# Eight constant TensorE products in the wait for a triangular solve

## What was changed

In each block that attends, TensorE runs eight constant products of 512 columns into bank 0. They stand behind the waits for the turned keys, the first query weighing and two zeroed buffers, and ahead of the first product of the joins.

```diff
 SPLIT = C // 2
+
+HELD_IN_SOLVE = 8
...
                     pe.wait_ge(kt_ready, H1)
                     pe.wait_ge(pm_ready, 1)
                     pe.wait_ge(p1_zeroed, 1)
                     pe.wait_ge(th_zeroed, 1)
+                    for _ in range(HELD_IN_SOLVE):
+                        occupy(p[0])
                     for kind, i, g in JOIN_ORDER:
                         if (kind, i, g) == (PART, TO_32, 1):
                             pe.wait_ge(pm_ready, 4)
```

## What the kernel has to compute

```python
x = x + delta_layer(layernorm(x))          # x: (4, 1024, 128)
for i in range(6):
    x = attn_layer(shift_tokens(x), ...) + x
    x = ffn_layer(shift_tokens(x), ...) + x

# delta_layer, per head (6 heads, key width 128, value width 32), token by token:
S = S * exp(g_t)
u = (v_t - k_t @ S) * b_t
S = S + outer(k_t, u)
o_t = q_t @ S
```

## Baseline

| | before |
|---|---|
| median of 3 runs (lowest to highest) | 852.5 us (850.96 to 853.05) |
| the profiled execution's own time | 855.0 us |
| its span on the slowest core (core 4) | 853.2 us |
| spans of the eight cores | 845.5 to 853.2 us |
| mean granted clock of TensorE, eight cores | 0.924 to 0.934 |
| TensorE matmul busy | 771.0 us (90%) |
| VectorE busy | 661.1 us (77%) |
| ScalarE busy | 549.0 us (64%) |
| GpSimd busy | 484.1 us (57%) |

### Profiler output for the unedited kernel

How to read it: one execution, slowest core, us unless ns; L and a number is a source line. 1 busy time by engine, 2 the same in 40 slices (tenths; PEclk the granted TensorE clock), 3 DMA queues, 4 the chain that set the end, 5 groups by cost and what they waited for, 6 DMA issues and landing times. The chain is left out here.

```text
span 853.2 us, 23742 instructions; the slowest of 8 cores (845.5 to 853.2 us)
## 1 busy us (share of the span) xinstructions
PE 771.0 (90%) x8877; PEld 573.6 (67%) x8877; DVE 661.1 (77%) x1359; ACT 549.0 (64%) x1165; POOL 484.1 (57%) x557
## 2 busy tenths in 40 slices
PE   3786599989679988999999999999999999999986
PEld 1465485556568635777777777777777777777775
DVE  1747743766863459999999999999999999999963
ACT  2556342546353246678777877788777877787764
POOL 2561502464340259867776777677776777666630
PEclk9978568678858999999999999999999999999999
DMA  4002100001100442253225322532244222222220
GB/s 100 1 1 48 30 2 1 1 0 38 30 13 12 154 154 63 66 187 71 71 58 169 91 67 61 157 102 66 62 133 126 63 65 60 69 58 71 52 52 17
DMA packets 57186, 56.38 MB, mean 66 GB/s; under 512 B 22896, under 2 KB 55408, under 8 KB 56304
## 3 DMA queue, kind: packets, MB, share of 16 engines
q1 hardware_dynamic: 57072, 54.86, 24.3%
HBM read 21.10 MB, written 1.90 MB: 27 GB/s over the span
## 5 line engine op out<-in xcount | busy, mean ns | idle before, releaser
L1955 POOL TENSOR_TENSOR turn<-turn,rs 128x512 f32<-128x512 f32 x120 | 124.2, 1047 | 85.3 <-ACT rs L1846 85.3
L1946 POOL TENSOR_TENSOR turn<-prod 128x512 f32<-128x512 f32 x120 | 153.1, 1276 | 6.7 <-DVE prod L2015 6.7
L2015 DVE TENSOR_TENSOR prod<-banks,tt_tabs 128x1024 f32<-128x1024 f32 x120 | 146.2, 1222 | 9.1 <-issue 4.4
L1651 PE MATMUL banks<-w2s,y 128*128 128x512 f32 x240 | 122.9, 593 | 0.0
L1975 POOL TENSOR_TENSOR sqh<-sq 128x256 f32<-128x256 f32 x120 | 86.6, 728 | 53.6 <-ACT sq L1822 53.6
L1669 PE MATMUL banks<-msk,turn 128*128 128x128 f32 x480 | 74.8, 278 | 5.0 <-DVE at_kx L2045 4.1
L1822 ACT ACTIVATE sq<-banks 128x512 f32<-128x512 f32 x120 | 69.9, 583 | 3.7 <-DVE prod L2015 3.6
L1709 PE MATMUL banks<-pre_v,pt 128*32 128x130 f32 x1920 | 66.4, 277 | 0.0
L1669 PEld LDWEIGHTS banks<-msk,turn 128*128 128x128 f32 x480 | 53.0, 141 | 17.4 <-issue 13.0
L1688 PE MATMUL banks<-at_kx,qt 128*32 128x128 f32 x1920 | 63.4, 272 | 0.0
L1651 PE MATMUL banks<-act_room,y 128*128 128x512 f32 x120 | 61.5, 597 | 0.6 <-ACT v_tok L1835 0.3
(11 more groups left out here) (242 smaller groups left out, 1797.6 us busy)
## 6 DMA issues: line engine op xcount, KB each, us to landing
pre_v<-v_tok SPq DMA_DIRECT2D x360, 65.0 KB, 2.1
w2s<-in_weights SPq DMA_DIRECT2D x4, 2713.5 KB, 11.7
pre_v<-v_tok SPq DMA_DIRECT2D x236, 32.5 KB, 1.9
act_room<-in_weights SPq DMA_DIRECT2D x1, 2713.5 KB, 12.6
act_room<-in_weights SPq DMA_DIRECT2D x1, 2048.0 KB, 8.0
w1s<-in_w SPq DMA_DIRECT2D x1, 966.0 KB, 8.4
lower<-pre_v SPq DMA_DIRECT2D x12, 64.0 KB, 1.8
sub_a<-lower SPq DMA_DIRECT2D x4, 192.0 KB, 2.8
```

The source lines that it names most:

```text
L1651: pe.matmul(a_bank(n), shifted(y, t), w[t // MT % WSLOTS][:, at:at + 512], start=True, stop=True).then_inc(proj_done, 1)
L1946: gp.tensor_tensor(turn[:, r % ROTS, :, :].rearrange(halves, s=2), prod[:, r % 2, 0, :, :].rearrange(halves, s=2), prod[:, r % 2, 1, :, :] ...
L1955: gp.tensor_tensor(turn[:, r % ROTS, :, :], turn[:, r % ROTS, :, :], along(rs[:, s % 2, kind, :], DH), ALU.mult).then_inc(rot_done, 1)
L2015: v.tensor_tensor(prod[:, r % 2, :, :, :], a_bank(n).rearrange("p (h d) -> p h d", h=HU).unsqueeze(1) .to_broadcast([P, 2, HU, DH]), tabs[ ...
```

## Timing with the edit

Change in run time: -0.43%.

| | before | after |
|---|---|---|
| median time | 853.05 us | 849.8 us (848.05 to 850.24) |
| ratio, 95% interval | | 0.9957 (0.9941 to 0.9973) |
| the profiled execution's own time, span | 855.0, 853.2 us | 849.51, 847.7 us |
| spans of the eight cores | 845.5 to 853.2 us | 839.9 to 847.7 us |
| mean granted clock, eight cores | 0.924 to 0.934 | 0.944 to 0.951 |

The medians are those of five runs each, the three of before that were shown first among them; the ratio leaves out one disturbed run of before (943.23 us). By the ratio the change made the kernel 3.7 us faster (0.43% of 853), by the medians 3.3, where 853.5 us had been forecast.

The account below looks back on a forecast made before the run. The prediction took TensorE's wait for VectorE's triangular solve, and the clock falling in it, as what the change acts on; 852.5 us plus 0.5 us lost in each of two blocks gave 853.5 us, range 842 to 857.

Parts of the forecast that it names:

- The cost of the products: In each attending block's wait for the solve: eight constant products at about 1.0 us each, about 8.0 us.
- this late start: First joins of the first block: constant products end at 92.6, 2.1 us after 90.52; about as late in the second.
- The clock in the joins: First block's joins: clock's fall moves from 88 to about 97 us, rise stays; first group's pieces give back 1 to 2 us.
- The forecast loss of 0.5 us a block: Each attending block: late start less what the pieces give back leaves 0 to 1 us, 0.5 in the middle.
- the other way: Joins of both blocks: clock stays up, saving 6 us each, 12 in all, for 840.5 us; faster overall given 0.27.
- 852.5 + 2 x 0.5: Whole kernel: 852.5 us plus a middle loss of 0.5 us in each of two attending blocks, giving 853.5 us.
- the row that shows the fall: 6-column products from 139.99 on: TensorE busy throughout 3.59 us, yet clock at mean 0.80 between 142 and 143.

## Looking back

### Why the prediction was wrong

The prediction said: eight constant products cost 8.0 us a block, the first joins start 2.1 us late, the clock's fall moves from 88 to about 97 us and its rise stays; at half a microsecond of loss a block the time is 853.5 us. Measured were 849.8 us, ratio 0.9957 (0.9941 to 0.9973).

- *The cost of the products.* 8.0 us a block were forecast, 7.1 measured (16 records in 7.11 us). The pace was taken from two products that took 1.99 us; three of them took 2.84 us in another run, so each further one costs about 0.86. The first joins started 1.4 us late in the first block and 1.7 in the second, not 2.1. The forecast charged this late start to the time in full, and that was wrong, for it is not on the path: with six products the first joins started as early as before and the block was no shorter (45.8 us against 45.2). The joins then wait for the second group of three heads, whose pieces of the solve come back from DRAM later and are transposed by VectorE, and that group's first products moved only from 14.6 to 15.0 us behind the last turned keys.
- *The clock in the joins.* It was forecast that the constant products hold the clock and the narrow joins behind them do not. This was right in kind. On the core that was read the clock fell at 92.8 us instead of 88.0, and not at 97, and came back at 120.1 instead of 122.1. The time at the lower clock in the first block's joins shrank from 34.1 to 27.3 us in most cores. In the mean this was worth little there: from the last turned keys to the value products the first block took 45.2 us against 45.3, the second 43.5 against 43.9. The forecast loss of 0.5 us a block did not come, nor did the 6 us of gain a block that the other way named (the clock up through the joins) would have brought. The mean hides a small gain: in five of the eight cores the first block took 44.6 to 44.8 us, where all eight had taken 45.1 to 45.6. The clock's rise lies 39.0 to 39.2 us behind the last turned keys in all cores before and in these five after, so the shorter joins are what moved their value products from 6.0 to 6.6 us behind the rise to 5.6 to 5.8. Of the three others two took 45.2 and 45.4 us and one 47.2.
- *The step that failed is the sum "852.5 + 2 x 0.5".* It counted a loss of 0.5 us in each of the two blocks, where none came, and ended at the two blocks: it took the stage behind the first one, the projections of the second block, as fixed. That stage holds products of 12 and of 6 columns between wide ones, and whether and when the clock falls in them goes with where the stage begins against the clock's last rise: over 48 cores of six kernels it took 90.2 to 90.7 us where the value products ahead of it began 5.5 to 5.8 us behind that rise, and 92.5 to 96.2 us at 6.1 to 6.7 us. The prediction had the row that shows the fall (3.59 us of 6-column products, with the clock at 0.80 in one microsecond) and used it only as evidence on narrow work. From the first block's value products to the second block's last turned keys the eight cores took 93.2 us in the mean before and 90.5 after, and the time at the lower clock between 128 and 215 us fell from 24.8 to 13.7 us.

**The main cause of the measured gain** is thus, as far as the runs show, the clock in the projection stage of the second block (2.7 us of the difference between the two profiles), and not in the joins that the products were put beside (0.5 us in the two blocks together). The strongest evidence is a kernel without any product in the solve: the kernel before with one 512-column product more at the end of the first block took 849.8 us, ratio 0.9964 (0.9950 to 0.9978), as good as the change within the intervals. Its joins were untouched and at the lower clock as before; the stretch behind them took 89.7 us. It shows that this stretch can give the whole gain. That it gave all of it in the change is not shown. Products of 6 columns for nearly the same delay gave 0.9986 (0.9972 to 0.9999), so a shift without wide work gives some of it. Twenty-four products of 6 columns in each solve, which kept TensorE as busy as the eight wide ones, gave 1.0002 (0.9981 to 1.0023); they left the clock's fall where it was and moved the next stage little against the clock's rise.

The time is that of the slowest of eight cores, and here the spread matters as much as the mean. Over 32 runs of the kernel before, 67 of 256 core spans lay over 849 us; over the five of the change, none of 40. The mean of the core spans fell by 1.8 us (846.1 to 844.3), the slowest core's by 3.4 (851.1 to 847.7). The single profile of before, with a mean of 848.2, caught worse cores than its average, so the 2.7 us of the stretch between overstate the mean effect. A second profile of the same code up to there, from the kernel with the products in the second block only, has 91.5 us for the stretch instead of 93.2; by the means of sixteen cores each it is 92.3 us without and 91.2 with eight products ahead in the first block. With the one product more at the end of the first block, 3 of 88 core spans lay over 849 us, against 39 of 168 of the kernel before beside it. None of the change's cores had an outcome as long as the 96.2 us of one core before, but with the products in the first block only two cores still took 95.3 and 95.4.

*What stays open.* The first block's products alone gave 0.9981 (0.9962 to 0.9999), the second's alone 1.0012 (0.9991 to 1.0033); together they gave 0.9957, more than the two add up to. In the profiles the second block takes 43.5 us with both, 44.7 with its own only and 44.4 with the first block's only, against 43.9 before. One wait of TensorE in its joins that nothing in the profile ends (marked "issue") is at most 1.0 us long with both and 1.8 to 2.4 us with either alone, at nearly the same instruction. That their length depends on the number of instructions ahead is a guess; no run isolated it.

The Trainium skill, "TensorE: Matmul & The Clock Gate", section "What's actually happening", says that the clock gate looks at activity in a window that runs freely and does not start with the kernel. The traces agree in that the clock's edges are not tied to the program: with the first block unchanged, its value products began 6.0 to 6.6 us behind the clock's rise in the profile before, and 5.5 to 7.3 us behind it in that of the kernel with the products in the second block only.

### What to carry to other kernels

Work added to hold TensorE's clock also moves everything behind it, and a stage that mixes wide and very narrow products may then meet the clock's edges in another way: look for the gain, or the loss, in the next such stage, on all cores, before it is put down to the place that was edited. Where several cores run the same program, look at the spread of their spans as well as the mean, since the slowest sets the time. And where a stage is this sensitive, try the cheapest shift first: here one product of 0.9 us at the end of a block did as much as sixteen in two waits.

### What the runs showed of the hardware that was not expected

- Twenty-four products of 6 columns kept TensorE busy for 7.52 us without a gap and the clock fell in the middle; eight of 512 columns, in 7.11 us, held it. Busy time on the page says nothing on that.
- The narrow products did not hold the clock, but they pay for its fall nearly twofold: of the 48 records that these twenty-four left, 19 fall into the 2 us from 84 on, with the clock at 0.94, and 11 into the next 2 us, at 0.50. A product of 512 columns took 1.10 us at the upper clock and 2.05 at the lower.
- More time at the upper clock is not less time as such. The kernel with products in the second block only had a higher mean clock than the kernel before (0.937 against 0.931 over all runs) and was not faster, ratio 1.0012 (0.9991 to 1.0033).
- The Trainium skill, "Runtime: NRT & Kernel Launch", section "Instruction fetch mechanics", says that an engine's instructions are fetched ahead in blocks and that crossing a block's border is mostly hidden. No run here shows that the "issue" waits of up to 2.4 us in streams of very short 32x32 products are such borders.
